# Self-attention with a convolution across heads: the third tap of two of eight heads moves to VectorE

### What does this kernel compute?

```python
# H = 16 heads, DH = 8, S = 64 keys, KS = 3 taps
Q, K, V = (split_heads(query @ W.T + b) for W, b in ((Wq, bq), (Wk, bk), (Wv, bv)))
scores = einsum('bhqd,bhkd->bhqk', Q, K) / sqrt(DH)
x = scores.transpose(0, 2, 1, 3).reshape(b * s, H, s)
x = conv_general_dilated(x, conv_w, window_strides=(1,), padding=[(1, 1)])   # conv_w: (H, H, 3)
x = x + conv_b[None, :, None]
weights = softmax(x.reshape(b, s, H, s).transpose(0, 2, 1, 3), axis=-1)
out = einsum('bhqk,bhkd->bqhd', weights, V).reshape(b, s, 128) @ Wo.T + bo
x1 = layernorm(query + out)
```

### What does the change do?

The third tap of heads 6 and 7 of a half leaves GpSimd. VectorE adds it into `near` instead, reading the padded keys from SBUF, after a drain. `far` and the product with it shrink from 8 heads (512 columns) to 6 (384 columns). The semaphore that tells TensorE that `near` is complete now comes after these two operations. On ScalarE the copy of the values (`copy_v`) now stands ahead of the first taps of heads 2 and 3, not behind them.

```diff
-        far = [tile(f"far{h}", [P, NB, HH, S]) for h in range(2)]
+        FAR = HH - 2
+        far = [tile(f"far{h}", [P, NB, FAR, S]) for h in range(2)]
...
# GpSimd
                 if w is not None:
                     shift_top(w[1], w[2], 0)
-                if c is not None:
-                    far_tap(c[0], 1 - p, h, 6)
...
# TensorE
-                    pe.wait_ge(far_pool, 2 * n + 2)
+                    pe.wait_ge(far_pool, n + 1)
...
-                for m, keys in enumerate((near, far)):
+                for m, (keys, columns) in enumerate(((near, HH * S), (far, FAR * S))):
                     for b in range(BT):
-                        last = nc.tensor.matmul(ps_s[s][64 * b:64 * b + 64, :],
+                        last = nc.tensor.matmul(ps_s[s][64 * b:64 * b + 64, 0:columns],
...
# ScalarE, copy_k
-                need(act, far_pool, 4 * c - 4)
+                need(act, far_pool, 2 * c - 2)
+                need(act, near_done, 2 * c - 2)
...
# ScalarE, step
+                if c is not None:
+                    copy_v(c, 1 - p, h)
                 if k is not None:
                     near_taps(k[0], 1 - p, h, k[2], 2)
-                if c is not None:
-                    copy_v(c, 1 - p, h)
...
# VectorE, middle_taps
-                if j == HH - 1:
-                    last.then_inc(near_done, 1)
+
+            def last_taps(p, half, n):
+                dve.drain()
+                for j in (FAR, FAR + 1):
+                    o = HH * half + j
+                    last = nc.vector.scalar_tensor_tensor(
+                        out=near[half][:, :, j, :], in0=kpad[p][:, :, 2:S + 2], scalar=consts["cw"][:, o, 2:3],
+                        in1=near[half][:, :, j, :], op0=ALU.mult, op1=ALU.add)
+                last.then_inc(near_done, 1)
...
# VectorE, step
                 middle(6, 7)
+                if k is not None:
+                    last_taps(1 - p, h, k[2])
                 if h == 0 and y is not None:
                     layernorm_stats(y)
```

More of the change, by code:

```diff
@@ L537, in middle_taps @@
                 o = HH * half + j
-                last = nc.vector.scalar_tensor_tensor(
+                nc.vector.scalar_tensor_tensor(
                     out=near[half][:, :, j, :], in0=ps_k, scalar=consts["cw"][:, o, 1:2],
                     in1=near[half][:, :, j, :], op0=ALU.mult, op1=ALU.add)
-                if j == HH - 1:
-                    last.then_inc(near_done, 1)
+            def last_taps(p, half, n):
[6 more added lines that the diff above has]
+                last.then_inc(near_done, 1)
             def row_top(n, g):
```

### What does the profiler show before the change?

How to read it: one execution, slowest core, us unless ns; L and a number is a source line. 1 busy time by engine, 2 the same in 40 slices (tenths; PEclk the granted TensorE clock), 3 DMA queues, 4 the chain that set the end, 5 groups by cost and what they waited for, 6 DMA issues and landing times. The chain is left out here.

```text
span 1227.0 us, 29477 instructions
## 1 busy us (share of the span) xinstructions
PE 1067.8 (87%) x9255; PEld 774.3 (63%) x9255; DVE 800.3 (65%) x2161; ACT 722.1 (59%) x1335; POOL 643.4 (52%) x833
## 2 busy tenths in 40 slices
PE   3799999999999999876767742399999999999977
PEld 1355555555555555544545532399999999999933
DVE  1678787878787778426666676366666666666548
ACT  1778888888888888446545542255555555555500
POOL 1766666666666666102766777344444444444424
PEclk9899999999999999868777765599999999999989
DMA  2101010101010100011211111111111111111167
GB/s 72 35 10 36 10 36 9 34 9 34 9 34 9 34 0 1 2 52 33 62 55 56 52 42 55 54 48 48 47 45 46 47 46 46 46 47 45 36 188 225
DMA packets 76950, 55.09 MB, mean 45 GB/s; under 512 B 11206, under 2 KB 71760, under 8 KB 76896
## 3 DMA queue, kind: packets, MB, share of 16 engines
q1 hardware_dynamic: 56704, 33.13, 9.7%
q0 software_dynamic: 8416, 16.93, 4.1%
q10 hardware_dynamic: 11776, 4.36, 1.3%
HBM read 32.68 MB, written 22.16 MB: 45 GB/s over the span
## 5 line engine op out<-in xcount | busy, mean ns | idle before, releaser
L538 DVE SCALAR_TENSOR_TENSOR near<-ps,c_cw,near 128x512 f32<-128x512 f32 x256 | 177.5, 744 | 32.8 <-ACT near L444 32.2
L1467 DVE TENSOR_TENSOR f_hidden<-ps,f_silu 128x512 f32<-128x512 f32 x135 | 93.4, 692 | 129.8 <-ACT f_silu L1442 112.2
L1374 POOL DMA_INDIRECT results<-f_y,f_place x135 | 134.8, 998 | 34.1 <-POOL f_gate L1372 20.0
L897 POOL DMA_INDIRECT rows<-row,to x128 | 125.4, 980 | 43.1 <-issue 43.1
L1398 PE MATMUL ps<-f_xT,f_w 128*128 128x128 f32 x1080 | 144.3, 277 | 0.0
L305 PE MATMUL ps<-near,qT 128*64 128x512 f32 x512 | 138.2, 618 | 6.6 <-POOL far L197 6.6
L1403 PE MATMUL ps<-f_xT,f_w 128*128 128x128 f32 x1080 | 143.5, 276 | 0.0
L1412 PE MATMUL ps<-f_w,f_hidden 128*128 128x128 f32 x1080 | 142.7, 275 | 0.3 <-DVE f_hidden L1467 0.3
L197 POOL TENSOR_TENSOR near<-kpad,c_cw 128x1024 f32<-128x1024 f32 x64 | 121.4, 1918 | 38.1 <-ACT kpad L425 38.1
L1437 ACT COPY f_w<-w_all 128x512 f32 x135 | 83.6, 619 | 97.3 <-PE ps L1412 95.6
L1398 PEld LDWEIGHTS ps<-f_xT,f_w 128*128 128x128 f32 x1080 | 133.1, 194 | 0.0
(11 more groups left out here) (202 smaller groups left out, 1879.6 us busy)
## 6 DMA issues: line engine op xcount, KB each, us to landing
f_row<-rows SPq DMA_DIRECT2D x135, 65.0 KB, 1.8
c_parts<-results SPq DMA_DIRECT2D x16, 512.0 KB, 4.6
staged<-in_L_ffn_w SPq DMA_DIRECT2D x24, 256.0 KB, 4.1
x_in<-in_x SPq DMA_DIRECT2D x16, 256.0 KB, 2.9
ctx_in<-in_ctx SPq DMA_DIRECT2D x16, 256.0 KB, 2.8
out<-c_done ACTq DMA_DIRECT2D x16, 256.0 KB, 3.9
results<-f_y,f_place POOLq DMA_INDIRECT x135, 2.3
rows<-row,to POOLq DMA_INDIRECT x128, 2.3
```

The costliest lines, as they stand in the source:

```text
L538: last = nc.vector.scalar_tensor_tensor(out=near[half][:, :, j, :], in0=ps_k, scalar=consts["cw"][:, o, 1:2], in1=near[half][:, :, j, :], ...
L897: pool.indirect_dma_start(rows, bass.IndirectOffsetOnAxis(to[p][:, t, n:n + 1], 0), row[p][:, t, n, :], None).then_inc(scattered[p], 16)
L1374: pool.indirect_dma_start(results, bass.IndirectOffsetOnAxis(place[s][:, 0:1], 0), y[s][:], None, bounds_check=last_place, oob_is_err=Fals ...
L1467: nc.vector.tensor_tensor(hidden[p][:], ps_3[p], silu[p][:], ALU.mult).then_inc(hidden_done, 1)
```

### How long did it take before?

| what | value |
|---|---|
| median of 3 runs | 1227.87 us (1227.51 to 1228.53) |
| time of the profiled execution | 1228.79 us |
| its span in the profile | 1227.0 us |
| busy over the span: TensorE, VectorE, ScalarE, GpSimd | 1067.8, 800.3, 722.1, 643.4 us |
| busy in the 450 us from 30 to 480 us: TensorE, VectorE, ScalarE, GpSimd | 442.85, 350.38, 373.81, 297.50 us |
| granted TensorE clock in the same 450 us | 0.99 of full speed |

### What was predicted before the run?

The prediction took TensorE to bound self-attention: 1227.9 us less 27.5 us for the shorter far product, plus 12 us of stall behind VectorE's added work, makes 1212 us, with 1203 to 1223 us as the range.

### Faster or slower?

The kernel now needs 1.2% less time.

The changed kernel took 1212.7 us (median of 4 runs, 1211.69 to 1213.57), against 1227.69 us (4 runs, 1225.67 to 1228.53) for the kernel before in the same comparison. The ratio is 0.9883, with a 95% interval of 0.987 to 0.9895: 15 us, or 1.2%, faster.

A forecast was written before the change was run, and what follows sets the result against it.

The forecast's parts named there:

- The saving: TensorE's far product in self-attention: 384 of 512 columns hold it 0.215 us less each, 27.5 us over 128 products, at most.
- The sum without any stall: Whole kernel if TensorE never stalls on VectorE's added work: 1201 us.
- The place of the stall: Even steps of self-attention: VectorE's normalisation ends late, delaying TensorE's value projection that needs its bank; odd steps almost free.
- The size of the stall: TensorE's wait in self-attention from VectorE's added work: about 0.75 us per pair of steps, 12 us over 16 pairs.
- its strongest way to be slower: VectorE's added operations, slowed in SBUF beside GpSimd, bound every step at about 15 us: about 1236 us; slower given 0.06.
- off the path: GpSimd in self-attention: it loses 32 operations, claimed not to count for the time.
- The values copied earlier: ScalarE's copy of the values in self-attention: moving it earlier keeps ScalarE from adding a wait; no size given.

### Why the prediction came true, and where it did not

The main cause of the outcome: TensorE bounded self-attention without a gap, and the change takes a quarter of the columns off one of its largest products. The saving comes in full: 27.5 us had been reckoned for it. With VectorE's added operations left out, the kernel took 1199.3 us where the kernel before took 1227.5, and pairs of steps fell from 29.41 and 30.15 us to 27.69 and 28.42. With the added operations in, 1212.7 us were measured, so VectorE's work costs 13.4 us of it. 1212 us had been predicted. The time is right, but its sum held an error of size and an omission that nearly cancelled (12 us of stall stood for the 13.4 us), and that they did is luck.

- **The saving.** It was said that a far product of 384 columns would hold TensorE 0.215 us less than the 0.86 us of before, 27.5 us in all. It held it 0.65 us, and its busy time fell from 132.6 to 105.1 us. This step held. The sum without any stall was given as 1201 us, though its terms make 1200.4; the kernel without the added operations took 1199.3.

- **The place of the stall.** It was said that the even steps, which carry the layer norm statistics, leave VectorE only 0.28 us of waiting, and that the normalisation would therefore end late and hold up the value projection of the next step, which shares its PSUM bank. The changed kernel shows that wait: `[0.54 <-DVE heads L572]` ahead of line 290, and a start 1.35 us after the far product where 0.65 us is the undisturbed distance. With the product put back to 512 columns and the added operations kept, pairs took 29.51 and 30.13 us, within 0.1 us of before, so it is not the work on VectorE by itself that costs time in the steady steps, but that work against a TensorE that comes earlier.

- **The size of the stall.** 0.75 us in every pair, 12 us in all, was too much. The figure did not follow from its own terms either: 1.5 us more work, less 0.28 us of idle time, plus 0.6 us by which TensorE runs ahead, less 1.19 us of slack make 0.63 us. Pairs without turned weights in the odd step lose 28.45 - 27.69 = 0.76 us against the kernel without the added operations, of which 0.71 us are the later start of the value projection (1.35 us after the far product, against 206.32 - 205.68 = 0.64 us there). Pairs in which TensorE turns (transposes) expert weights ahead of the value projection in the odd step lose only 28.75 - 28.42 = 0.33 us. There that work fills most of the wait: the value projection starts 0.15 us later, and the other 0.18 us come in small gaps behind it, whose cause was not traced. Over 8 pairs of each kind this would make 8.7 us; the 14 pairs behind the second key projection show 7.3. The prediction took one pair, of the first kind, for all.

- **The start, which the sum left out.** In the first step there are no scores to wait for, and TensorE waits until the first keys are built. The added operations lie on that path: the first scores began at 41.67 us and not at 38.93, and the second key projection at 54.93 us, 3.2 us later than in the kernel before and 4.9 us later than with the added operations left out (50.0 us). Most of that is the rival mechanism that the prediction named as its strongest way to be slower, that operations with both operands in SBUF get slow beside GpSimd's work. It is real, but it met only two of 64 operations, which took 1.72 and 2.41 us against 0.74 to 0.75 us for the rest. With the keys read from PSUM all 64 took 0.74 to 0.75 us, these two together 2.65 us less, the second key projection came 2.96 us earlier, and the kernel took 1209.5 us. Of these 2.96 us, 1.22 go with TensorE's clock, which the prediction had not counted: the granted clock was 0.50 at the first scores and rose to 1.00 at about 47 us in the changed kernel, at about 42.7 us with the keys read from PSUM and at about 43 us with the added operations left out. GpSimd, which the prediction called off the path, was the last that the first scores of the kernel before waited for, in this one step (`[6.57 <-POOL far L197]`). But with its operations taken off and none added on VectorE the first scores began at 38.64 us, only 0.3 us earlier. In the steady steps GpSimd's multiplications are over when the added operations begin: in one step the last one ran from 218.15 to 220.09 us, and the added operations from 223.30 us.

- **The values copied earlier.** The prediction gave this one sentence, that it keeps ScalarE from adding a wait. With the added operations in place, the whole gain hangs on it. With the copy put back behind the key taps and all else as changed, the kernel took 1229.2 us and its pairs 29.43 and 30.12 us, and TensorE waited for that copy for 1.18 and 0.37 us in the two steps of a pair. The move alone, in the kernel before, gave 1226.0 against 1227.9 us, with its pairs unchanged. So neither part is worth much without the other: at TensorE's old pace the copy was just in time (in one step of the kernel before it ended at 237.99 us and the product that needs it began at 238.04). Two things then make it late, a TensorE that comes earlier and VectorE's added work, for which the exponential ahead of the copy waited 1.50 us in the odd step. They were not taken apart by a run. An estimate from the trace without the added operations: with the 1.42 us of key taps ahead of it, the copy would end about 0.2 and 0.4 us (or 0.1 and 0.4 us, where the odd step turns weights) after TensorE begins the product that needs it, some 0.5 to 0.6 us in a pair, where 1.55 us of waiting were measured with them.

By parts, the changed kernel against the one without the added operations, up to the first context transposes of cross-attention (517.68 and 503.71 us, 14.0 us apart, of which 13.4 us are left in the medians of the whole kernel): 54.93 - 50.0 = 4.9 us in the start, 398.90 - (441.62 - 50.0) = 7.3 us in the 14 steady pairs that follow, and the remaining 1.8 us behind the last key projection, which were not taken apart.

What more there is behind the stall is only half known. With the value projection moved behind the next transposes the kernel took 1209.3 us and not the 1206.5 us expected, as TensorE then waited for ScalarE's copy of the turned weights, up to 0.8 us at a time, and in the pairs without turned weights in the odd step 0.35 us stay unexplained. That this copy is late because the exponential ahead of it waits for VectorE is read from the program order and was not tested.

### What carries over to other kernels?

When the bounding engine gets shorter steps, list every semaphore it waits on in a step and the slack of each at the old pace: a hand-over that was only just in time before (here ScalarE's copy of the values) can take the whole gain if it is not moved too. Work put on an engine with a quarter of its time free is not free where a step has no gap behind the new place, so look at each kind of step, and at the first one, where there is nothing to hide behind. Two changes that each move the time by less than 0.2% (1229.2 and 1226.0 us, where the kernel before took 1227.5 and 1227.9) can be worth 1.2% together; try them in pairs before discarding them.

### What did the runs show of the hardware?

VectorE's multiply-and-add over 128x512 fp32 elements took nearly the same time with one operand in PSUM (742 ns on average) and with both in SBUF (743 to 754 ns) as long as GpSimd did not multiply. When both worked on SBUF they took turns: GpSimd's operation ended at 36.79 + 1.89 = 38.68 us and VectorE's 0.55 us later, at 39.23 us; GpSimd's next one then took 2.38 us instead of 1.89 and ended at 41.02 us, and VectorE's next one again 0.55 us later, at 41.57 us. With one of VectorE's operands in PSUM neither engine slowed (0.74 to 0.75 us and 1.9 us). The Trainium skill, on the page SBUF — State Buffer, section SBUF: two separate sides, calls the port pair that VectorE and GpSimd share "an **exclusive lock**, not a bandwidth split", taken also by a VectorE operation with two SBUF inputs against a GpSimd operation that reads SBUF. The trace agrees: each of these operations ended a fixed time after the other engine's had ended (VectorE's 0.55 us both times), as if it had stood still until then, and GpSimd's operation was longer by 0.49 us, near the 39.23 - 38.64 = 0.59 us for which VectorE's went on into it.

The far product's hold on TensorE went with its columns: 0.86 us for four matmuls of 512 columns and 0.65 us for four of 384, a quarter less, at a granted clock of 1.00. At the first scores of self-attention, after a wait of 6.57 us in the kernel before and 9.86 us in the changed one, the granted clock was 0.50 and four matmuls of 512 columns took 1.98 us, where they take 1.08 us at 1.00.
